# Two graph layers: the features' pairs start 136 numbers apart instead of 129, and the sums of a PSUM bank 136 words apart instead of 129

## The chip, the cores and the metric

The kernel runs on one core of a Trainium2 chip. The metric is the device time of one execution in microseconds (us), as the median of several executions. The engines are TensorE (PE: matmuls, with PEld for the loading of its weights), VectorE (DVE), ScalarE (ACT), GpSimd (POOL) and SyncE (SP); POOL, SP and ACT also issue the transfers.

## The reference

`x` is 8192 rows of 128 numbers, `adj` an 8192 by 8192 matrix of integers, of which about one in a thousand is 1 and the others are 0.

```python
h = jnp.maximum(_layernorm(x, axis=-1), 0.0)
x = x + _L0_gnn_ref(h, adj, L0_gnn_a)
h = jnp.maximum(_layernorm(x, axis=-1), 0.0)
x = x + _L1_gnn_ref(h, adj, L1_gnn_w1, L1_gnn_w2, L1_gnn_w3, L1_gnn_bias)
```

`_L0_gnn_ref` is an attention over neighbours: the scores are `leaky_relu(h @ a[:128] + (h @ a[128:]).T)`, put to minus infinity where `adj` is not above 0, followed by a softmax along each row and a product with `h`. `_L1_gnn_ref` adds up `(adj == k) @ (V @ wk)` for k of 1, 2 and 3, and a bias.

## The kernel before

All work of interest is in `fast_layers`. The 8192 target nodes are cut into 8 blocks (index `i`) of 1024, the 8192 source nodes into 64 groups of 128 (index `j`). One **unit** is one block and two groups; there are 256 units (32 per block), and `UNITS` lists them in the order in which all engines walk through them. The position of a unit in its block is `pos`.

For a unit `n`:

- POOL issues the load of its piece of the adjacency matrix (L1065, `load(n)`), 32-bit integers in memory and bytes in `a8`. At most `FLIGHT` = 12 loads are on their way: load n+12 is issued once load n has landed. `a8` has `KEPT` = 36 places, so load n also waits until unit n-36 is done with its place.
- DVE makes the weights of the attention, `both[n % 3]`, in two instructions of 1024 numbers (L1128, `masks(n)`), once the load has landed and PE has used the buffer of unit n-3. Every weight is a pair of fp16 numbers that lie next to each other: `hi` (index 1) and `lo` (index 0).
- PE multiplies (`weigh(n)`, L1437 to L1474): for both groups `j`, and for each of the eight target tiles `t`, three matmuls add to the sum `acc(i, t)`.

The features `h` that PE multiplies with also stand as two fp16 numbers each, a head and a tail: `ef[:, j, 0, :]` and `ef[:, j, 1, :]`. Each of these is a row of `D1` = 129 numbers, 128 features and one that adds up the softmax's denominator. They are the moving operand (128x129), `hi` and `lo` the loaded weights (128x128):

```python
nc.tensor.matmul(acc(i, t), hi, ef[:, j, 0, :], ...)   # L1459
nc.tensor.matmul(acc(i, t), hi, ef[:, j, 1, :], ...)   # L1461
nc.tensor.matmul(acc(i, t), lo, ef[:, j, 0, :], ...)   # L1463
```

A unit so has 16 of each of the three lines, and the 256 units have 4096 of each. All of `ef` lies in one tile, `factors` (named `fp_ef` in the profile), packed: row (j, k) starts at number 129 x (2j + k) of its partition. The sums lie in PSUM, three to a bank (`PART` = 3): sum t starts at word 129 x (t % 3) of its bank.

In the first block (i = 0), `ef` is still being written: ACT (L952, L954) and DVE (L1280, `value_tails`) make it in pieces, and PE also adds up the mean of `h` there with `ef` as the weights (L1471, four matmuls a unit).

After each block, DVE's `finish(i)` (L1153 to L1176) reads the sums, divides them and adds `x`. It stands in DVE's order behind the masks of `pos` 4 of the second block and of `pos` 2 of every later one. ACT and DVE then normalise the rows, and PE turns and projects them at `pos` 14 and 16 (L1500, L1508). In a unit that is `direct`, PE also adds the second layer's products of this unit (L1490, `add_near`, eight matmuls of 128x512), and DVE looks the unit's integers over (L1137). There are 112 such units, most of them in the later blocks.

When all units are done, PE works through the second layer's other products (L1518), with the adjacency bytes loaded again, and turns the results back (L1544). The tiles `oT` and `rows` of this part lie in the first 32768 bytes of `factors`.

Each engine runs its own stream in program order, and semaphores alone tie them. No scheduler and no planner is at work.

Of the kernel before, what the change touches and what calls it, by code (L numbers as in the profile page):

```python
# [18 lines left out]
P = 128  # L19
N = 8192  # L20
D = 128
NT = N // P
WB = 1024
NB = N // WB
TB = WB // P
# [3 lines left out]
NPAIR = NT // 2  # L29
MP = NB * NG // 2  # L30
D1 = D + 1
CH = 4
NCH = NT // CH
LC = 8
H = NB // 2
KC = LC // CH
NLC = NT // LC
# [26 lines left out]
PART = 3  # L64
# [4 lines left out]
F16 = mybir.dt.float16  # L69
# [160 lines left out]
def scores_phase(nc, name, ident, ones, x, a2, h, h1c, h2c, mean_h, h1b=None):  # L230


    with Phase(nc, name) as ph:
# [3 lines left out]
        total = ph.sb("total", [P, LC, D])  # L237
        hT = ph.sb("hT", [D, 2, CH * P])
        pT = ph.ps("pT", [D, 2, CH * P])
        pH = ph.ps("pH", [P, 2, 512])  # L240
        pB = ph.ps("pB", [P, 2, CH * P]) if h1b is not None else None
        pM = ph.ps("pM", [P, 512])
# [5 lines left out]
        with nc.Block() as block:  # L248
            def on_pe(pe, normed):
                pe.wait_ge(a_wide, 3)  # L250
                for k in range(NCH + 1):
                    if k < NCH:
                        pe.wait_ge(normed, (k + 1) * CH)
                        pe.sem_inc(norm_seen, 1)
# [34 lines left out]
            def dve_step(dve, k):  # L289
                if k == 0:  # L290
                    nc.vector.memset(h[:, :, D:D1], 1.0).then_inc(mean_out, 1)
                if k < NCH:
# [128 lines left out]
def general_attention(nc, x, adjG, h, h2c, h1b, mb, mean_h, x1):  # L421

    with Phase(nc, "at") as ph:
# [7 lines left out]
        acc = ph.ps("acc", [P, TB, 512])  # L431
        num = ph.sb("num", [P, TB, D1])
        alone, den, inv = (ph.sb(n, [P, TB]) for n in ("alone", "den", "inv"))
# [14 lines left out]
        with nc.Block() as block:  # L448
# [34 lines left out]
            def _(dve):  # L483
# [3 lines left out]
                with dve.Fori(0, NB) as i:  # L487
# [22 lines left out]
                    dve.wait_ge(p_used[1], (i + 1) * NPAIR + 1)  # L510
                    nc.vector.tensor_copy(num[:, :, :], acc[:, :, 0:D1]).then_inc(drained, 1)
                    dve.wait_ge(drained, i + 2)
# [18 lines left out]
            def _(pe):  # L531
                def step(i, q, b, first):
                    pe.wait_ge(p_ready[b], i * NPAIR + q + 2)
                    for t in range(TB):
                        last = nc.tensor.matmul(acc[:, t, 0:D1], pw[:, b, t * P:(t + 1) * P],
                                                h[:, bass.ds(q * 2 + b, 1), :].squeeze(1), start=first, stop=False,
# [153 lines left out]
def general_layers(nc, ident, ones, x, adjG, a2, ws, bias, x1, out):  # L690

    with Phase(nc, "ge") as ph:
        with Phase(nc, "g0") as p0:
            h = p0.sb("h", [P, NT, D1])
            h1c, h2c = p0.sb("h1c", [P, NT]), p0.sb("h2c", [P, NT])
# [23 lines left out]


def pairs_of(factors):
    return factors[:, :].rearrange("p (t k d) -> p t k d", t=NT, k=2)


def fast_layers(nc, ident, x, adjG, a2, a_rows, w1, bias, a8d, rise_row, part_row, x1, out, bad):
# [8 lines left out]
    with Phase(nc, "fp") as ph:  # L734
        spread_ok = ph.sb("spread_ok", [P, 1])
        mean_h = ph.sb("mean_h", [P, D])
        factors = ph.sb("ef", [P, NT * 2 * D1], F16)
        rise = ph.sb("rise", [P, 2, WB])
        a8 = ph.sb("a8", [P, KEPT, UNIT], F8)
        both = ph.sb("both", [P, MASKS, 2, WB, 2], F16)  # L740
# [32 lines left out]
        bank = ph.ps("bank", [P, 8, 512])  # L773
# [39 lines left out]
        x1h = x1.rearrange("(s c t p) d -> s p c t d", p=P, t=4, s=2)  # L813
        ot = out.rearrange("(s c t p) d -> s p c t d", p=P, t=4, s=2)
        ef = pairs_of(factors)
        tiles = x.rearrange("(t p) d -> p t d", p=P)
        across = rise[:, 1, 0:2 * D].rearrange("p (k d) -> p k d", k=2)
# [12 lines left out]
            return 16 * (n // FLIGHT + 1)  # L830

        def acc(i, t):
            return bank[:, 3 * (i % 2) + t // PART, t % PART * D1:(t % PART + 1) * D1]

        def side(i, k):
            return bank[:, 3 * (i % 2) + k, :]
# [10 lines left out]
        with nc.Block() as block:  # L847
# [258 lines left out]
            def _(dve):  # L1106
# [46 lines left out]
                def finish(i):  # L1153
                    dve.wait_ge(masks_used, (i + 1) * UB)
                    side3 = 3 * (i % 2)
                    nc.vector.tensor_copy(den[:, 0:2 * PART].rearrange("p (k q) -> p k q", k=2),
                                          bank[:, side3:side3 + 2, 0:PART * D1].rearrange("p k (q d) -> p k q d", d=D1)
                                          [:, :, :, D]).then_inc(weighed, 1)
                    nc.vector.tensor_copy(den[:, 2 * PART:TB],
                                          bank[:, side3 + 2, 0:(TB - 2 * PART) * D1].rearrange("p (q d) -> p q d", d=D1)  # L1160
                                          [:, :, D]).then_inc(weighed, 1)
                    dve.wait_ge(weighed, i * WEIGH + 2)
                    nc.vector.tensor_scalar(alone[:, :], den[:, :], 0.0, None, ALU.is_equal).then_inc(weighed, 1)
                    dve.wait_ge(weighed, i * WEIGH + 3)
                    nc.vector.tensor_tensor(den[:, :], den[:, :], alone[:, :], ALU.add).then_inc(weighed, 1)
                    dve.wait_ge(weighed, i * WEIGH + 4)
                    nc.vector.reciprocal(inv[:, :], den[:, :]).then_inc(weighed, 1)
                    dve.wait_ge(x_in, (i + 1) * 16)
                    for t in range(TB):
                        nc.vector.scalar_tensor_tensor(out=xin[:, t, :], in0=mean_h[:, :], scalar=alone[:, t:t + 1],  # L1170
                                                       in1=xin[:, t, :], op0=ALU.mult, op1=ALU.add).then_inc(fin, 1)
                    dve.wait_ge(weighed, (i + 1) * WEIGH)
                    for t in range(TB):
                        dve.wait_ge(fin, i * FIN + t + 1)
                        nc.vector.scalar_tensor_tensor(out=xin[:, t, :], in0=acc(i, t)[:, 0:D], scalar=inv[:, t:t + 1],  # L1175
                                                       in1=xin[:, t, :], op0=ALU.mult, op1=ALU.add).then_inc(fin, 1)  # L1176
# [183 lines left out]
                for n in range(NU):  # L1360
                    i, pos, p = UNITS[n]
# [22 lines left out]
                    if i:  # L1384
# [11 lines left out]
                        if pos == 18:  # L1396
                            tails(i - 1)
                finish(NB - 1)
                dve.wait_ge(checked, NDIRECT)
                check_again(0)  # L1400
# [269 lines left out]
def graph_layers(nc, x, adjG, a2, a_rows, w1, w2, w3, bias, out):  # L1670
    x1 = nc.dram_tensor("x1_scratch", (N, D), F32, kind="Internal").ap()
    a8d = nc.dram_tensor("a8_scratch", (NB * NG, P, GW), U8, kind="Internal").ap()
    rise_row = nc.dram_tensor("rise_scratch", (NT, P), F32, kind="Internal").ap()
    part_row = nc.dram_tensor("part_scratch", (NB, D, 2, 512), F32, kind="Internal").ap()
    with Phase(nc, "top") as ph:
        bad = ph.sb("bad", [P, 1], I32)
        ident = ph.sb("ident", [P, P])
        fast_layers(nc, ident, x, adjG, a2, a_rows, w1, bias, a8d, rise_row, part_row, x1, out, bad)
        refused = nc.values_load(bad[0:1, 0:1], min_val=0, max_val=1)
        with nc.If(refused > 0):  # L1680
            clear_semaphores(nc)
            with Phase(nc, "gc") as constant:
                ident, ones = constants(nc, constant)
                general_layers(nc, ident, ones, x, adjG, a2, [w1, w2, w3], bias, x1, out)
# [25 lines left out]
```

## Time and profile before

| | us |
|---|---|
| median of 3 runs | 1249.84 (1249.8 to 1250.3) |
| the profiled execution | 1248.69 |
| its span, first to last instruction | 1246.9 |
| PE busy | 1216.6 (98%) |
| PEld busy | 968.3 |
| DVE busy | 910.2 (73%) |
| ACT busy | 166.1 |
| POOL busy | 144.9 |

The span is the time from the first instruction to the last; the profiled execution's own time is 1.8 us longer, and the runs' median 1.15 us longer again. A busy share is an average over the whole program. A matmul's duration is much longer than the time until the next one starts, since matmuls are pipelined: what a stream of them costs is read from start to start. The granted clock of TensorE was 1.00 in nearly every stretch, which is its 2.4 GHz level.

### The profile page before, as it was taken

Reading aid. Unit: us, or ns where it says so; the run is one execution under the profiler, and the core shown is the slowest. Engines: PE = TensorE matmul, PEld = TensorE weight load, DVE = VectorE, ACT = ScalarE, POOL = GpSimd, SP = SyncE. Lnnn points to the kernel's source line nnn. Section 1 sums busy time; section 2 is a strip of 40 time slices with the busy share of each in tenths; the row PEclk is TensorE's granted clock in tenths of the full one; section 3 lists DMA queues with packets and bytes.
Section 4 is the critical chain, followed back from the end, with each engine's and each line's share of the span. In section 5 each row is a group of like instructions: output and inputs, shape, how many; then the busy total and the mean of one; then the engine's idle time right before and its main releaser. Section 6 shows DMA issues by size and latency. Waiting matters only on the chain.

```text
span 1246.9 us, 33861 instructions
## 1 busy us (share of the span) xinstructions
PE 1216.6 (98%) x14866; PEld 968.3 (78%) x14866; DVE 910.2 (73%) x1281; ACT 166.1 (13%) x562; POOL 144.9 (12%) x271
## 2 busy tenths in 40 slices
PE   6899999999999999999999999999999999999997
PEld 5799999989989988888888888888788544444443
DVE  9899998897897788778877787778677554553322
ACT  7580030020021002001100120001100100000000
POOL 3211111111111111111111111100000000000000
PEclk9999999999999999999999999999999999999999
DMA  9999999999999999999999998831110673953402
GB/s 189 119 179 166 177 174 174 177 184 174 166 178 161 148 151 160 148 138 158 140 135 123 149 118 91 77 44 35 36 36 2 207 266 109 367 215 137 168 35 69
DMA packets 105863, 177.06 MB, mean 142 GB/s; under 512 B 8608, under 2 KB 41568, under 8 KB 105712
## 3 DMA queue, kind: packets, MB, share of 16 engines
q0 software_dynamic: 38944, 75.06, 56.0%
q1 hardware_dynamic: 39520, 79.74, 18.7%
q10 hardware_dynamic: 27248, 20.06, 5.3%
q8 instruction: 119, 1.95, 0.6%
q14 instruction: 32, 0.26, 0.1%
HBM read 326.31 MB, written 49.84 MB: 302 GB/s over the span
## 4 chain that ended last, share of the span: by engine, by line
PE 77%; DVE 2%; issue 0%; ACT 0%; DVEq 0%
PE fp_bank L1518 19%; PE fp_bank L1490 15%; PE fp_bank L1461 14%; PE fp_bank L1459 14%; PE fp_bank L1463 14%; DVE fp_seen L1148 1%; PE fp_bank L1508 1%; PE fp_bank L1544 1%; PE fp_bank L1500 0%; DVE fp_both L1128 0%; DVE fp_ef L1423 0%; DVE fp_xin L1175 0%; ACT fp_values L946 0%; DVE fp_ef L1428 0%; DVEq L1147 0%
## 5 line engine op out<-in xcount | busy, mean ns | idle before, releaser
L1128 DVE SCALAR_TENSOR_TENSOR fp_both<-fp_rise,fp_pair,fp_a 128x1024 f32<-128x1024 f32 x511 | 630.6, 1281 | 168.7 <-issue 167.3
L1459 PE MATMUL fp_bank<-fp_ef,fp_both 128*128 128x129 f16 x4096 | 715.2, 219 | 7.7 <-DVE fp_both L1128 4.9
L1461 PE MATMUL fp_bank<-fp_ef,fp_both 128*128 128x129 f16 x4096 | 715.7, 223 | 0.0
L1463 PE MATMUL fp_bank<-fp_ef,fp_both 128*128 128x129 f16 x4096 | 715.1, 218 | 0.0
L1459 PEld LDWEIGHTS fp_bank<-fp_ef,fp_both 128*128 128x128 f16 x4096 | 396.7, 97 | 22.7 <-issue 9.2
L1461 PEld LDWEIGHTS fp_bank<-fp_ef,fp_both 128*128 128x128 f16 x4096 | 399.2, 97 | 13.2
L1463 PEld LDWEIGHTS fp_bank<-fp_ef,fp_both 128*128 128x128 f16 x4096 | 407.9, 100 | 0.0
L1065 POOL DMA_DIRECT2D fp_a<-in_adjG x256 | 136.0, 534 | 679.2 <-DMA fp_a<-in_adjG 370.9
L1490 PE MATMUL fp_bank<-fp_a,fp_values 128*128 128x512 fp8e4 x896 | 211.6, 379 | 0.0
L1518 PE MATMUL fp_bank<-fp_a,fp_values 128*128 128x512 fp8e4 x832 | 183.2, 379 | 0.0
L1518 PEld LDWEIGHTS fp_bank<-fp_a,fp_values 128*128 128x128 f16 x832 | 81.4, 98 | 94.3
L1490 PEld LDWEIGHTS fp_bank<-fp_a,fp_values 128*128 128x128 f16 x896 | 83.1, 98 | 79.3
L1148 DVE SCALAR_TENSOR_TENSOR fp_seen<-fp_a,fp_seen 128x1024 int32<-128x1024 int32 x52 | 63.7, 1225 | 49.9 <-DMA fp_a<-a_scratch 48.3
L1137 DVE SCALAR_TENSOR_TENSOR fp_seen<-fp_a,fp_seen 128x512 int32<-128x512 int32 x112 | 76.7, 685 | 0.0
L1518 PE MATMUL fp_bank<-fp_both,fp_values 128*128 128x512 fp8e4 x320 | 72.3, 379 | 0.0
L905 ACT ACTIVATE fp_part<-fp_bank,fp_bcol,fp_unscale 128x512 f32<-128x512 f32 x14 | 10.1, 775 | 386.4 <-PE fp_bank L1490 386.4
L1518 PEld LDWEIGHTS fp_bank<-fp_both,fp_values 128*128 128x128 f16 x320 | 31.3, 98 | 37.8
L1148 DVE SCALAR_TENSOR_TENSOR fp_seen<-fp_both,fp_seen 128x1024 int32<-128x1024 int32 x20 | 24.5, 1225 | 21.9 <-DMA fp_both<-a_scratch 21.1
L911 ACT ACTIVATE fp_tmp<-fp_xin 128x128 f32<-128x128 f32 x56 | 16.5, 297 | 124.5 <-DVE fp_xin L1175 124.5
L1423 DVE SCALAR_TENSOR_TENSOR fp_ef<-fp_bank,fp_unscale,fp_a 128x512 f32<-128x512 f32 x14 | 10.4, 750 | 30.7 <-PE fp_bank L1518 30.7
L1089 POOL DMA_DIRECT2D fp_ef<-x_scratch x2 | 3.4, 1706 | 243.2 <-DMA x_scratch<-fp_xin 166.7
L930 ACT ACTIVATE fp_tmp<-fp_xin,fp_shift,fp_rstd 128x128 f32<-128x128 f32 x64 | 25.5, 481 | 29.1 <-DVE fp_shift L1198 29.1
(125 smaller groups left out, 431.0 us busy)
## 6 DMA issues: line engine op xcount, KB each, us to landing
fp_a<-in_adjG POOLq DMA_DIRECT2D x256, 256.0 KB, 36.2
a_scratch<-fp_a SPq DMA_DIRECT2D x144, 256.0 KB, 25.4
fp_a<-a_scratch SPq DMA_DIRECT2D x52, 512.0 KB, 6.1
fp_both<-a_scratch SPq DMA_DIRECT2D x20, 512.0 KB, 7.1
fp_xin<-in_x ACTq DMA_DIRECT2D x8, 512.0 KB, 27.0
x_scratch<-fp_xin ACTq DMA_DIRECT2D x8, 512.0 KB, 26.7
fp_ef<-x_scratch POOLq DMA_DIRECT2D x2, 2048.0 KB, 18.3
out<-fp_ef ACTq DMA_DIRECT2D x16, 256.0 KB, 2.3
```

The costliest lines, as they stand in the source:

```text
L911: nc.scalar.activation(tmp[:, t, :], xin[:, t, :], ACT.Copy, accum_out=total[:, t:t + 1]).then_inc(added, 1)
L930: nc.scalar.activation(tmp[:, t, :], xin[:, t, :], ACT.Relu, bias=shift[:, t:t + 1], scale=rstd[:, t:t + 1]).then_inc(normed, 1)
L1065: pool.dma_start(a8[:, n % KEPT, :].bitcast(U8), adjG[i * NG + p // 2, :, p % 2 * 2:p % 2 * 2 + 2, :].rearrange("p t w -> p (t w)")).then_ ...
L1128: nc.vector.scalar_tensor_tensor(out=both[:, n % MASKS, jj, :, :].rearrange("p w k -> p (w k)").bitcast(F32), in0=rise[:, i % 2, :], scala ...
L1137: nc.vector.scalar_tensor_tensor(out=seen[:, 0:UNIT // 4], in0=a8[:, n % KEPT, :].bitcast(I32), scalar=OTHER_BITS, in1=seen[:, 0:UNIT // 4 ...
L1148: nc.vector.scalar_tensor_tensor(out=seen[:, :], in0=again[f % SLOTS][:, i % H, :, :].rearrange("p j w -> p (j w)") .bitcast(I32), scalar= ...
L1459: nc.tensor.matmul(acc(i, t), hi, ef[:, j, 0, :], start=fresh, stop=False, skip_group_check=True)
L1461: nc.tensor.matmul(acc(i, t), hi, ef[:, j, 1, :], start=False, stop=False, skip_group_check=True)
L1463: last = nc.tensor.matmul(acc(i, t), lo, ef[:, j, 0, :], start=False, stop=False, skip_group_check=True)
L1490: last = nc.tensor.matmul(near(half), vw[:, j, k, :], a8[:, n % KEPT, at:at + 512], start=(first and jj == 0 and k == 0), stop=False, skip ...
L1508: last = nc.tensor.matmul(side(i, k)[:, q * P:(q + 1) * P], hT[:, k, q * P:(q + 1) * P], wt[:, :], start=True, stop=True)
L1518: last = nc.tensor.matmul(chunk(c), vw[:, g * GT + jj, k2, :], again[f % SLOTS][:, k, jj, half * 512:(half + 1) * 512], start=(fresh and j ...
```

## The change

`ef` gets rows of 136 numbers, of which 129 are used as before, so that row (j, k) starts at number 136 x (2j + k). In bytes the rows start 272 apart instead of 258. The tile grows from 33024 to 34816 bytes a partition, and the tiles allocated behind it lie 1792 bytes further on. In PSUM, sum t starts at word 136 x (t % 3) of its bank; three sums then take 408 of the bank's 512 words. The two copies of `finish` that collect the denominators follow. Every instruction has the operands, sizes and place in the order that it had; only addresses differ.

```diff
+DE = 136
 ...
 def pairs_of(factors):
-    return factors[:, :].rearrange("p (t k d) -> p t k d", t=NT, k=2)
+    return factors[:, :].rearrange("p (t k d) -> p t k d", t=NT, k=2)[:, :, :, 0:D1]
...
-        factors = ph.sb("ef", [P, NT * 2 * D1], F16)
+        factors = ph.sb("ef", [P, NT * 2 * DE], F16)
...
         def acc(i, t):
-            return bank[:, 3 * (i % 2) + t // PART, t % PART * D1:(t % PART + 1) * D1]
+            return bank[:, 3 * (i % 2) + t // PART, t % PART * DE:t % PART * DE + D1]
...
-                                          bank[:, side3:side3 + 2, 0:PART * D1].rearrange("p k (q d) -> p k q d", d=D1)
+                                          bank[:, side3:side3 + 2, 0:PART * DE].rearrange("p k (q d) -> p k q d", d=DE)
                                           [:, :, :, D]).then_inc(weighed, 1)
                     nc.vector.tensor_copy(den[:, 2 * PART:TB],
-                                          bank[:, side3 + 2, 0:(TB - 2 * PART) * D1].rearrange("p (q d) -> p q d", d=D1)
+                                          bank[:, side3 + 2, 0:(TB - 2 * PART) * DE].rearrange("p (q d) -> p q d", d=DE)
                                           [:, :, D]).then_inc(weighed, 1)
```

## Rows read from the trace of the kernel before

**Rows 1.** The page's chain that ended last: shares by engine, then by line.
```profile
PE 77%; DVE 2%; issue 0%; ACT 0%; DVEq 0%
PE fp_bank L1518 19%; PE fp_bank L1490 15%; PE fp_bank L1461 14%; PE fp_bank L1459 14%; PE fp_bank L1463 14%; DVE fp_seen L1148 1%; PE fp_bank L1508 1%; PE fp_bank L1544 1%; PE fp_bank L1500 0%; DVE fp_both L1128 0%; DVE fp_ef L1423 0%; DVE fp_xin L1175 0%; ACT fp_values L946 0%; DVE fp_ef L1428 0%; DVEq L1147 0%
```

**Rows 2.** Blocks 0, 1, 2, 7: busy PE, PEld, DVE, ACT, POOL; clock, DMA share, GB/s.
```profile
45.00:135.00 90.00, 85.70 (x1538) 85.23 (x1539) 87.10 (x86) 36.13 (x123) 15.48 (x29) 1.00 1.06 163
135.00:235.30 100.30, 98.47 (x1628) 95.46 (x1626) 88.29 (x97) 13.00 (x47) 15.93 (x30) 1.00 1.06 175
235.30:341.00 105.70, 105.23 (x1626) 97.29 (x1624) 89.43 (x99) 13.16 (x48) 16.47 (x31) 1.00 1.06 177
...
831.00:977.40 146.40, 146.40 (x1884) 119.00 (x1881) 100.34 (x117) 14.61 (x50) 0.00 (x0) 1.00 0.09 27
```

**Rows 3.** The three lines one by one: duration ns min/median/max, first and last start.
```profile
L1459 PE MATMUL fp_bank<-fp_ef,fp_both x4096: 217/219/231, 45.1 to 977.1; 128*128 128x129 f16 x196
L1461 PE MATMUL fp_bank<-fp_ef,fp_both x4096: 221/223/225, 45.1 to 977.2; 128*128 128x129 f16 x196
L1463 PE MATMUL fp_bank<-fp_ef,fp_both x4096: 217/218/221, 45.2 to 977.2; 128*128 128x129 f16 x196
L1461 PEld LDWEIGHTS fp_bank<-fp_ef,fp_both x4096: 96/97/99, 45.1 to 977.1; 128*128 128x128 f16 x196
L1463 PEld LDWEIGHTS fp_bank<-fp_ef,fp_both x4096: 97/99/103, 45.1 to 977.2; 128*128 128x128 f16 x196
```

**Rows 4.** Timeline of all engines inside a unit: start us, us, engine, line.
```profile
746.92 0.22 PE L1459 MATMUL fp_bank<-fp_ef,fp_both 128*128 128x129 f16 x1
...
746.97 0.22 PE L1461 MATMUL fp_bank<-fp_ef,fp_both 128*128 128x129 f16 x1
746.98 0.10 PEld L1463 LDWEIGHTS fp_bank<-fp_ef,fp_both 128*128 128x128 f16 x1
747.03 0.22 PE L1463 MATMUL fp_bank<-fp_ef,fp_both 128*128 128x129 f16 x1
```

**Rows 5.** Chain in order of time: start us, us, what.
```profile
911.83 1.73 PE fp_bank L1490 x8
...
938.77 1.73 PE fp_bank L1490 x8
...
1059.02 155.40 PE fp_bank L1518 x720
```

**Rows 6.** PE's waits at L1459, up to 100 us (first two), and after.
```profile
PE fp_bank L1459 <- issue: 2.7, 3, 1.2
PE fp_bank L1459 <- DVE fp_both L1128: 2.1, 3, 1.0
...
PE fp_bank L1459 <- DVE fp_both L1128: 2.9, 3, 1.8
```

**Rows 7.** L1459 alone up to 69.9 us: PE busy and count, PEld busy and count.
```profile
0.00:69.90 69.90, 19.71 (x112) 10.83 (x112) 1.00 1.06 157
```

**Rows 8.** DVE's timeline around the first `finish`.
```profile
147.59 2.48 DVE L1128 SCALAR_TENSOR_TENSOR fp_both<-fp_rise,fp_pair,fp_a 128x1024 f32<-128x1024 f32 x2 [0.28 <-issue]
...
153.16 2.15 DVE L1175 SCALAR_TENSOR_TENSOR fp_xin<-fp_bank,fp_inv,fp_xin 128x128 f32<-128x128 f32 x8
155.23 4.86 DVE L1128 SCALAR_TENSOR_TENSOR fp_both<-fp_rise,fp_pair,fp_a 128x1024 f32<-128x1024 f32 x4
```

**Rows 9.** Counts up to a time: loads (L1065), masks (L1128), matmuls (L1459).
```profile
0.00:334.85 334.85, 57.91 (x109) 1.00 1.06 171
...
0.00:343.80 343.80, 237.13 (x194) 1.00 1.06 171
...
0.00:350.75 350.75, 270.62 (x1553) 150.39 (x1553) 1.00 1.06 171
```

**Rows 10.** POOL's timeline: the next load's issue, the 110th.
```profile
336.35 0.53 POOL L1065 DMA_DIRECT2D fp_a<-in_adjG  x1 [3.12 <-DMA fp_a<-in_adjG]
```

**Rows 11.** The writing of the tails, by line: count, busy us, mean ns, idle before.
```profile
L1280 DVE TENSOR_TENSOR fp_ef<-fp_values,fp_ef 128x1032 f16<-128x1032 f32 (+2 forms) x10 | 10.1, 1013 | 1.8 <-ACT fp_values L954 1.8
```

## The prediction

> **What bounds the kernel now.** I read the chain that ended last first. It is PE nearly throughout, and the three lines of `weigh` (L1459, L1461, L1463) have 14% of the span each [rows 1]. The stretches say the same block by block: from block 2 on PE is busy for all but half a microsecond, and so is set by its own instructions; in blocks 0 and 1 it has gaps of 4.3 and 1.8 us, where DVE is nearly as full (87.1 of 90.0 us in block 0) [rows 2]. The clock is 1.00 in all of these, so no part of the time hangs on it. The transfers' share is at 1.06 up to block 2 and then falls to 0.09: the loads run at their own limit early and far ahead later.
>
> The next view is each of the three lines by itself. They have the same shape, 128x129 fp16 against 128x128 weights, and the same count, 4096. Yet L1461's matmul takes 223 ns in the median and the others 219 and 218, with hardly any overlap (221 to 225 against 217 to 221, one end of L1459 at 231 aside) [rows 3]. The timeline shows the same from start to start: L1461 begins 0.05 us after L1459, but L1463 0.06 us after L1461 [rows 4]. So every third matmul holds the array some nanoseconds longer.
>
> What sets L1461 apart is in the code. Its moving operand is `ef[:, j, 1, :]`, which starts at byte 258 x (2j + 1): always 2 bytes past a multiple of 4. L1459 and L1463 read `ef[:, j, 0, :]`, from byte 516 x j, always a multiple of 4, while its place modulo 16 walks through 0, 4, 8 and 12 with j. Since their durations keep to 217 to 221 ns all the same, the finer place costs nothing that can be seen; what costs is the odd half word. The sums begin at words 0, 129 and 258 of a bank for all three lines alike, so the place in PSUM can't be what tells L1461 from the others.
>
> **The change part by part.**
>
> *The rows of `ef` 272 bytes apart.* Now every row starts at a multiple of 16, and L1461 stands as L1459 and L1463 do. Its price has three readings. By the medians it is 223 less 219 or 218, so 4 to 5 ns. By whole units: six direct units lie between 911.83 and 938.77 us, 26.94 / 6 = 4.490 us each, and of that eight L1490 matmuls of 512 columns take 8 x 155.40 / 720 = 1.727 us [rows 5]. What is left, 2.763 us, is 48 matmuls. A matmul of 512 columns takes 215.8 ns, 2.5 more than 512 / 2.4; with the same 2.5 on 129 columns one takes 56.25 and 48 take 2.700 us. The 0.063 us over, put on 16 L1461s, is 3.9 ns each. So the bounds are 3.9 and 5 ns; I take 4.6, nearer to the medians, which are of the line itself. That is 16 x 4.6 = 73.6 ns a unit, and 256 x 73.6 ns = 18.8 us in all.
>
> The page of the Trainium skill "TensorE: Matmul & The Clock Gate", section "Wait — 56ns, not 53.3ns?", gives start to start as columns / 2.4 GHz plus about 2.5 ns, with no term for where an operand starts. For 129 columns that is 56.25 ns, so a unit would be 2.70 us for any address; the trace has 2.763, so something is there that the rule leaves out, and rule and row together don't say what. The page "SBUF — State Buffer", section "Operand start alignment", calls a 16-bit operand at 2 bytes past a multiple of 4 legal, and says of its runs that they timed nothing.
>
> *Where the gain doesn't reach the end.* A faster PE gains nothing over a stretch that ends with PE waiting for DVE. Up to 100 us PE waits six times in `weigh`, 4.8 us in all [rows 6]; the last of these waits ends at unit 7, since exactly 112 = 7 x 16 of L1459 have started by 69.9 us [rows 7]. So 7 units are lost. After that there are three waits of 2.9 us together, at the `finish` of blocks 0, 1 and 2 [rows 6]. There DVE, from the end of a given unit of PE, has a chain of fixed length: the masks at 147.59, `finish` until 155.31, then the next masks at 155.23 + 2.48 us [rows 8]. PE has two buffers of masks and one unit under way to cover it. The units which PE does meanwhile, 3, 4 and 3 of them, end in a wait, so their gain is lost, 10 in all. With 17 of 256 units lost, 239 x 73.6 ns = 17.6 us remain. From block 3 on PE doesn't wait at L1459 at all, so the cover is there.
>
> *Is DVE able to follow?* The two masks of a unit cost 4.86 - 2.48 = 2.38 us where they run without a pause [rows 8], against 2.763 - 0.074 = 2.69 us for the shortest unit that PE can have then. Block 0 is the tight place: DVE is busy for 87.1 of its 90.0 us [rows 2], and 25 units sooner by 73.6 ns leave 88.2. It holds, the more so as busy time counts the end of a mask and the start of the next twice.
>
> *Are the loads able to follow?* They keep their pace, since up to block 3 they wait for their own queue. The 98th load (n = 97) has landed when the 110th is issued, at 336.35 us [rows 9, 10]. Its masks begin shortly before 343.8 us, with the 194th L1128 (two a unit, less one in unit 0), and its matmuls shortly before 350.75 us, with the 1553rd L1459 [rows 9]. By then 81 units count, so the masks come 81 x 73.6 ns = 6.0 us earlier, and 343.8 - 336.35 - 6.0 = 1.4 us of lead remain there, about the least of any unit. Behind this stand another 350.75 - 343.8 - 2.48 = 4.5 us, for which the masks are ready before PE takes them. So the loads cost nothing, by a small margin.
>
> *The sums 136 words apart.* Sums at word 0 of a bank (t = 0, 3, 6) and at words 129 and 258 come in turn within the same 217 to 221 ns of L1463 [rows 3]. So nothing on PE, and `finish` reads as many numbers with another step. At nothing.
>
> *The writing of `ef`, and the tiles moved by 1792 bytes.* ACT and DVE write as many numbers as before. DVE's ten instructions for the tails take 10.1 us in all [rows 11], three of them ahead of unit 7, where they count; a tenth more or less on each would be 0.3 us. No row shows either, so at nothing, with 0.3 us on both sides. And 1792 is a multiple of 64, so no moved tile changes its place within 64 bytes. After the last unit, the rest of the program starts from PE's end and moves with it.
>
> The sum is 1248.69 - 17.6 = 1231.1 us for a profiled execution, and with the 1.15 us by which the runs' median lies above it, 1249.84 - 17.6 = **1232.2 us**.
>
> **The rivals.**
>
> *The time belongs to the weights.* L1461's long step is also the one in which the weights of L1463 are loaded, from 746.98 us [rows 4], and those are `lo`, which change from `hi`. That load takes 99 ns in the median, L1461's own 97 [rows 3]. If `lo` is what costs, nothing moves: 1249.8 us. For it speaks that trace and code can't part the two, as both occur in the same step. Against it, going from `lo` back to `hi` in the next step costs nothing, and `lo` starts on a multiple of 4 where `hi` doesn't. (By the rule of columns alone of the Trainium skill's page "TensorE: Matmul & The Clock Gate", the address would do nothing either, and the time would be this rival's.)
>
> *The loads come too late.* If faster consumption delays loads through what else is on the queues, the lead of 1.4 + 4.5 us is used up around units 77 to 112, and at most what was won by then is lost, 6.0 us: 1232.2 + 6.0 = 1238.2 us. Later the lead returns.
>
> *Slower: rows that all start alike collide.* Now the two reads of a step, `ef` and the weights, start in one place modulo 16 bytes, where before they varied. If such reads met in one bank of the memory, L1459 and L1463 would take L1461's step as well, and L1461 keep its own: 8192 x 4.6 ns = 37.7 us more, 1287.5 us. It decides from 2.3 ns on each of those 8192, which then eats 4096 x 4.6 ns. Against it: of the rows that L1459 reads one j in four starts on a multiple of 16 already, as does one in four of L1463's, whose durations all end at 221 ns [rows 3]: there is no slow quarter.
>
> **How the numbers follow.** The forecast has a chance of 0.74, the late loads 0.07, the weights 0.14, the collision 0.05. A measurement of this kernel can tell about 0.2% (2.5 us) from no change. So faster is 0.81, same 0.14, slower 0.05. The range starts at 1229.5 us, near to what all 256 units at 5 ns would give (20.5 us: 1229.3), and ends at 1238.5 us, which holds the late loads and the lower price of 3.9 ns (239 x 16 x 3.9 = 14.9 us: 1234.9). It leaves out the two last cases, 0.19.
>
> **What would show it.** L1461's median falls from 223 to 218 or 219 ns, and L1463's weight load from 99 to 97. A direct unit of block 7 lasts 4.42 us instead of 4.49. Block 6 ends up 2.4 us shorter (32 x 73.6 ns), block 0 by 1.8 us; the waits at L1459 grow from 7.7 to about 9 us; L1518 keeps 155.40 us for its 720. If L1461 stays at 223 ns, the address was not the cause, and if it falls but the span doesn't, the gain is in DVE's or the loads' waits.

## The result, and the profile after

The changed kernel takes 1238.97 us (median of 6 runs, 1238.06 to 1242.38) against 1250.27 us of the kernel before in 6 runs (1249.8 to 1251.58). The ratio is 0.9913, with a 95% interval of 0.9901 to 0.9926. That is 11.3 us less. The forecast was 17.6 us less, 1232.2 us, and the range ended at 1238.5 us, half a microsecond too early. The profiled execution took 1238.48 us, its span is 1236.9 us, 10.0 less than before.

In the changed file every line number of `weigh` is one higher. The three lines of [rows 3] now read (duration ns min/median/max, first and last start us):

```profile
L1460 PE MATMUL fp_bank<-fp_ef,fp_both x4096: 217/220/231, 45.5 to 966.8; 128*128 128x129 f16 x196
L1462 PE MATMUL fp_bank<-fp_ef,fp_both x4096: 217/220/220, 45.5 to 966.9; 128*128 128x129 f16 x196
L1464 PE MATMUL fp_bank<-fp_ef,fp_both x4096: 218/220/220, 45.6 to 967.0; 128*128 128x129 f16 x196
```

The line that stood out doesn't any more: 223 ns became 220. But the other two went up, from 219 and 218 to 220. The three medians add up to 660 ns before and after, so the durations by themselves show no gain at all. What shows it is the first and the last start: the matmuls of `weigh` spanned 45.1 to 977.2 us before and span 45.5 to 967.0 us now, 932.2 and 921.5, which is 10.7 us less.

The chain in order of time has the answer to [rows 5] (start us, us, what; L1491 is the L1490 of before, L1519 the L1518):

```profile
902.20 1.73 PE fp_bank L1491 x8
...
924.43 1.73 PE fp_bank L1491 x8
...
1048.73 155.40 PE fp_bank L1519 x720
```

These are five direct units in 22.23 us, 4.446 us each instead of 4.490, while the 720 matmuls behind still take 155.40. A unit won 0.044 us, not 0.074.

PE's waits in `weigh`, up to 100 us and after, answer to [rows 6]:

```profile
PE fp_bank L1460 <- issue: 2.8, 3, 1.2
PE fp_bank L1460 <- DVE fp_both L1129: 2.3, 3, 1.2
...
PE fp_bank L1460 <- DVE fp_both L1129: 3.3, 3, 2.0
```

They stand at the same six and three places and grew from 7.7 to 8.4 us together.

Below, "steps" are the times in ns from the start of one matmul of `weigh` to the start of the next, as means over all units from unit 8 on, worked out from the starts in the trace of the profiled execution; steps of 75 ns and more (waits, other work between, stretches of a lower clock) are left out. The first is from the head's matmul with `hi` to the next, the second from that of the tail, the third from that with `lo`. Before they were 56.2, 60.7, 55.9, together 172.8. After they are 56.6, 56.7, 56.7, together 170.0.

### The profile page after: what moved, and what is told of

Same layout as the page of the kernel before. It is cut to its first block, busy times and chain, and to the rows that moved or that the text cites. A ratio compares the mean times of both kernels' runs of the same rounds, so it can differ in the third digit from the quotient of the medians.

```text
span 1236.9 us, 33861 instructions
## 1 busy us (share of the span) xinstructions
PE 1205.5 (97%) x14866; PEld 957.2 (77%) x14866; DVE 909.2 (74%) x1281; ACT 166.1 (13%) x562; POOL 145.0 (12%) x271
## 3 DMA queue, kind: packets, MB, share of 16 engines
q0 software_dynamic: 38944, 75.06, 56.2%
## 4 chain that ended last, share of the span: by engine, by line
PE 77%; DVE 2%; issue 0%; ACT 0%; DVEq 0%
PE fp_bank L1519 19%; PE fp_bank L1491 15%; PE fp_bank L1460 14%; PE fp_bank L1464 14%; PE fp_bank L1462 14%; DVE fp_seen L1149 1%; PE fp_bank L1509 1%; PE fp_bank L1545 1%; PE fp_bank L1501 0%; DVE fp_both L1129 0%; DVE fp_ef L1424 0%; DVE fp_xin L1176 0%; ACT fp_values L947 0%; DVE fp_ef L1429 0%; DVEq L1148 0%
## 5 line engine op out<-in xcount | busy, mean ns | idle before, releaser
L1460 PE MATMUL fp_bank<-fp_ef,fp_both 128*128 128x129 f16 x4096 | 704.3, 220 | 8.5 <-DVE fp_both L1129 5.6
L1464 PE MATMUL fp_bank<-fp_ef,fp_both 128*128 128x129 f16 x4096 | 704.3, 220 | 0.0
L1462 PE MATMUL fp_bank<-fp_ef,fp_both 128*128 128x129 f16 x4096 | 704.3, 220 | 0.0
L1491 PE MATMUL fp_bank<-fp_a,fp_values 128*128 128x512 fp8e4 x896 | 211.7, 379 | 0.0
L1519 PE MATMUL fp_bank<-fp_a,fp_values 128*128 128x512 fp8e4 x832 | 183.2, 379 | 0.0
L1519 PEld LDWEIGHTS fp_bank<-fp_a,fp_values 128*128 128x128 f16 x832 | 81.4, 98 | 94.3
L1491 PEld LDWEIGHTS fp_bank<-fp_a,fp_values 128*128 128x128 f16 x896 | 83.2, 98 | 79.3
L1519 PE MATMUL fp_bank<-fp_both,fp_values 128*128 128x512 fp8e4 x320 | 72.3, 379 | 0.0
L1519 PEld LDWEIGHTS fp_bank<-fp_both,fp_values 128*128 128x128 f16 x320 | 31.3, 98 | 37.8
```

What stands on the lines that cost most here:

```text
L1460: nc.tensor.matmul(acc(i, t), hi, ef[:, j, 0, :], start=fresh, stop=False, skip_group_check=True)
L1462: nc.tensor.matmul(acc(i, t), hi, ef[:, j, 1, :], start=False, stop=False, skip_group_check=True)
L1464: last = nc.tensor.matmul(acc(i, t), lo, ef[:, j, 0, :], start=False, stop=False, skip_group_check=True)
L1491: last = nc.tensor.matmul(near(half), vw[:, j, k, :], a8[:, n % KEPT, at:at + 512], start=(first and jj == 0 and k == 0), stop=False, skip ...
L1519: last = nc.tensor.matmul(chunk(c), vw[:, g * GT + jj, k2, :], again[f % SLOTS][:, k, jj, half * 512:(half + 1) * 512], start=(fresh and j ...
```

## The experiments

The places below are bytes modulo 16 of the heads' and the tails' rows in `factors`, whose own address is a multiple of 64. The median and the ratio to the kernel before (95% interval), taken on the same chip, come with each run. The tiles behind `ef` (among them `both`, with the weights) start at a multiple of 64 bytes in the kernels before and changed.

| run | heads, tails | columns | steps | sum | us | ratio |
|---|---|---|---|---|---|---|
| before | 4j, 4j + 2 | 129 | 56.2, 60.7, 55.9 | 172.8 | 1250.1 to 1250.8 | |
| changed | 0, 0 | 129 | 56.6, 56.7, 56.7 | 170.0 | 1238.97 | 0.9913 (0.9901 to 0.9926) |
| rows_only | 0, 0 | 129 | 56.7, 56.7, 56.7 | 170.0 | 1240.26 | 0.9920 (0.9904 to 0.9937) |
| sums_only | 4j, 4j + 2 | 129 | 56.6, 60.7, 55.9 | 173.2 | 1252.02 | 1.0016 (1.0006 to 1.0025) |
| rows_130 | 8j, 8j + 4 | 129 | 56.0, 60.3, 55.8 | 172.1 | 1248.55 | 0.9984 (0.9974 to 0.9993) |
| all_odd | 2, 2 | 129 | 57.5, 57.5, 57.5 | 172.4 | 1249.56 | 0.9995 (0.9986 to 1.0005) |
| heads_odd | 4j + 2, 4j + 4 | 129 | 56.6, 58.5, 56.9 | 172.0 | 1248.09 | 0.9978 (0.9968 to 0.9989) |
| order_swapped | 4j, 4j + 2 | 129 | 56.1, 56.2, 60.7 | 173.0 | 1251.32 | 1.0006 (0.9996 to 1.0016) |
| rows_132 | 0, 8 | 129 | 55.9, 60.3, 55.9 | 172.1 | 1247.81 | 0.9976 (0.9967 to 0.9986) |
| all_eight | 8, 8 | 129 | 56.7, 56.7, 56.7 | 170.0 | 1240.17 | 0.9922 (0.9905 to 0.9938) |
| all_four | 4, 4 | 129 | 56.6, 56.7, 56.7 | 170.0 | 1239.48 | 0.9917 (0.9900 to 0.9934) |
| heads_eight | 8, 0 | 129 | 55.9, 55.9, 58.4 | 170.1 | 1238.83 | 0.9913 (0.9896 to 0.9929) |
| rows_132_pad | 0, 8 | 129 | 55.9, 60.3, 55.9 | 172.1 | 1247.60 | 0.9979 (0.9969 to 0.9989) |
| heads_eight_pad | 8, 0 | 129 | 55.9, 55.9, 58.4 | 170.1 | 1240.33 | 0.9918 (0.9901 to 0.9934) |
| before_pad | 4j, 4j + 2 | 129 | 56.2, 60.7, 55.9 | 172.8 | 1250.52 | 0.9997 (0.9988 to 1.0007) |
| cols_130 | 0, 0 | 130 | 56.6, 56.7, 56.7 | 170.0 | 1239.28 | 0.9915 (0.9899 to 0.9932) |
| short_tail | 0, 0 | 129, 128, 129 | 56.7, 55.8, 56.7 | 169.1 | 1237.46 | 0.9901 (0.9883 to 0.9919) |
| cols_136 | 0, 0 | 136 | 59.2, 59.1, 59.2 | 177.5 | 1268.04 | 1.0143 (1.0126 to 1.0160) |
| cols_130_rows_132 | 0, 8 | 130 | 55.9, 60.3, 55.9 | 172.1 | 1247.81 | 0.9976 (0.9966 to 0.9987) |
| cols_128_rows_132 | 0, 8 | 128 | 55.8, 55.8, 55.8 | 167.5 | 1232.79 | 0.9853 (0.9836 to 0.9870) |

### One half of the change alone

**rows_only** against the changed kernel: the sums go back to 129 words (here and in the two copies of `finish`).

```diff
+DS = 129
...
-            return bank[:, 3 * (i % 2) + t // PART, t % PART * DE:t % PART * DE + D1]
+            return bank[:, 3 * (i % 2) + t // PART, t % PART * DS:t % PART * DS + D1]
```

> The rows of ef 136 numbers apart, the sums of a bank 129 words apart as before. In the changed kernel all three lines start 56.7 ns apart, 170.0 ns for the three, where before it was 56.2, 60.7 and 55.9, 172.8 for the three. Every theory of mine puts that down to the rows of ef: the time is that of the changed kernel, 1239 us (within 1.5 us), and 170.0 ns. The rival, that the place of the sums has a part in it, gives something in between: up to 1250 us and up to 172.8 ns.

**sums_only**: the same with `DE = 129` and `DS = 136`.

> The sums of a bank 136 words apart, the rows of ef 129 numbers apart as before. If the place of the sums does nothing, the time is that of the kernel before, 1250 us, and the three lines start 56.2, 60.7 and 55.9 ns after each other. If it is what slowed L1459 and L1463 from 56.2 and 55.9 to 56.7 ns, they show 56.7 here too while L1461 stays at 60.7, which is 174.1 ns for the three and 1255 us.

The rows alone give 170.0 ns and the whole gain. The sums alone give none; with the old rows they even made the first step 0.4 ns longer, and the time 0.16% (0.06 to 0.25%), so their place is not quite nothing there. With the new rows no difference shows (170.0 in rows_only and in the changed kernel).

### What the odd start costs

**rows_130** is `DE = 130` with `DS = 136`: rows at multiples of 4 bytes. **all_odd** begins `ef` one number later:

```diff
-    return factors[:, :].rearrange("p (t k d) -> p t k d", t=NT, k=2)[:, :, :, 0:D1]
+    return factors[:, 1:1 + NT * 2 * DE].rearrange("p (t k d) -> p t k d", t=NT, k=2)[:, :, :, 0:D1]
...
-        factors = ph.sb("ef", [P, NT * 2 * DE], F16)
+        factors = ph.sb("ef", [P, NT * 2 * DE + 2], F16)
```

> The rows of ef 130 numbers (260 bytes) apart, all at multiples of 4 bytes but only one in four at a multiple of 16; the sums 136 words apart. Theory A: 129 columns take 56.7 ns in a stream wherever they start at a multiple of 4, and an odd start adds 2.8 ns, which before was shown as 4 to 5 ns on L1461 and given back on its neighbours. Then 56.7 ns for each of the three and 1239 us. Theory B: rows at multiples of 16 cost L1459 and L1463 0.5 and 0.8 ns each in the changed kernel, and the odd start alone 4.6 ns. Then about 56 ns for each of the three, 168.3 for the three, and 1233 us.

> As the changed kernel, but all of ef begins one number (2 bytes) later, so that every row starts 2 bytes past a multiple of 16 and all three lines read an odd start. Theory A (2.8 ns for each odd start): 59.5 ns each, 178.4 for the three, 3824 x 8.4 ns = 32 us more than 1239, so 1271 us. Theory B (4.6 ns each): 60.7 each, 182 for the three, 1285 us. Theory C, that what costs is the change between an odd and an even place from one matmul to the next and not the odd start: nothing more than in the changed kernel, 56.7 ns each and 1239 us.

Both took my cause away. With rows at multiples of 4, no row is odd any more, and L1463 (the L1461 of before) still stands out (duration ns, rows_130):

```profile
L1461 PE MATMUL fp_bank<-fp_ef,fp_both x4096: 217/218/232, 46.4 to 976.0; 128*128 128x129 f16 x196
L1463 PE MATMUL fp_bank<-fp_ef,fp_both x4096: 220/222/224, 46.4 to 976.1; 128*128 128x129 f16 x196
L1465 PE MATMUL fp_bank<-fp_ef,fp_both x4096: 217/218/220, 46.5 to 976.2; 128*128 128x129 f16 x196
```

Of the 2.8 ns that the three can win, 0.7 go with the odd start and 2.1 remain. And with all rows odd but alike, three odd starts cost 2.4 ns together, no more than one did before. Neither 2.8 nor 4.6 ns per odd start (theories A and B) nor a cost of the change between odd and even alone (C) describes that. One thing was not held, though: `ef` is 4 bytes longer in all_odd and in heads_odd below, which puts the tiles behind it, the weights among them, 32 bytes past a multiple of 64, and in no other run. No run parts that from the odd start.

**heads_odd** (`DE = 137`, begun one number later) makes two odd starts in three; **order_swapped** is the kernel before with `lo x head` ahead of `hi x tail`.

> As the changed kernel, but the rows are 137 numbers apart and all begin one number later: the heads (read by L1459 and L1463) start 2 bytes past a multiple of 4, the tails (L1461) at a multiple of 4. Two odd starts in three instead of the one of the kernel before. Theory A: 170.0 + 2 x 2.8 = 175.6 ns for the three, 21 us more than 1239, so 1260 us. Theory B: 170 + 2 x 4.6 = 179.2 ns, 1274 us. Theory C (the change of place costs, twice in every three matmuls as in the kernel before): 172.8 ns, 1250 us.

> The kernel before (rows of 129, sums 129 words apart), with L1461 and L1463 in swapped order: hi x head, lo x head, hi x tail. If the odd start of the tails' row is what costs, the long step is now that from the third matmul to the next first one, with about 60.7 ns, and the others show about 56; the three take 172.8 ns and the time is 1250 us. If the loading of lo is what costs, the long step is the first, in which lo is loaded. If the shown lengths of the neighbours depend on the place in the three and not on the row, 56.2 and 55.9 stay where they are.

Two odd starts cost less than one (172.0 against 172.8). Sorted by j, the starts in these traces also tell the four places of a row apart. In the kernel before, heads at 0, 4, 8 and 12 with tails 2 bytes on take 172.7, 172.7, 172.7 and 173.1 ns for the three: the finer place does nearly nothing there, as long as the tail keeps its distance. In heads_odd, (2, 4) takes 171.5, (6, 8) 171.8, (10, 12) 171.9 and (14, 0) 172.9, so there it does. rows_130 has 172.0 to 172.3 at its two places, (0, 4) and (8, 12). In order_swapped the long step moved to the third place, behind the tail's matmul, while the weights `lo` are loaded for the second. So the long step belongs to the tail's row, and not to the weights, the rival that the trace of before couldn't part from it. The longer weight load goes with the step as well: in order_swapped the load of `hi` behind the tail's matmul has the 99 ns in the median, and that of `lo` 97.

### Rows that stand alike

**rows_132** is `DE = 132`; **all_eight** and **all_four** are the changed kernel with `ef` begun 4 or 2 numbers later (and 32 numbers more in the tile); **heads_eight** is `DE = 132` begun 4 numbers later. In all of them `DS = 136`.

> The rows of ef 132 numbers (264 bytes) apart: heads at a multiple of 16 bytes, tails 8 bytes past one. With rows 130 apart (multiples of 4) the three lines still took 172.1 ns, with all rows 2 bytes past a multiple of 16 they took 172.4 (57.5 each), and with all at multiples of 16 170.0. Theory D, that what costs is that head and tail stand at different places modulo 16: about 172.1 ns for the three with the excess on L1461, 1248.5 us. Theory E, that each row off a multiple of 16 costs 0.8 ns, as in the run with all rows 2 bytes late: 170.8 ns and 1242 us. Theory F, that multiples of 8 are enough: 170.0 ns and 1239 us.

> Rows 136 numbers apart and all of ef 8 bytes later (the tile is 64 bytes longer, so that the tiles behind keep their place modulo 64): every row 8 bytes past a multiple of 16. Theory D (only a difference between head and tail costs): 56.7 ns each, 170.0, 1239 us. Theory E (each row off 16 costs 0.8): 57.5 each, 172.5, 1249 us. Theory F (multiples of 8 are enough): 170.0 and 1239 us.

> As the one before, with all of ef 4 bytes later instead of 8. Theory D: 170.0 ns for the three and 1239 us, as head and tail stand alike. Theory E: 57.5 ns each and 1249 us. Theory F, in which a row has to start at a multiple of 8: 172 to 172.5 ns and about 1249 us.

> Rows 132 numbers apart and all of ef 8 bytes later: heads 8 bytes past a multiple of 16, tails at a multiple of 16, the reverse of the first of these four. Theory D: 172.1 ns for the three; in the run with odd heads the excess stood on L1463 instead of L1461 where the head was at 14 and the tail at 0 modulo 16, so I expect it on L1463 here too. 1248.5 us. Theory E: two rows in three off 16, 171.7 ns and 1246 us. Theory F: 170.0 ns and 1239 us.

Rows 4 or 8 bytes past a multiple of 16 cost nothing where head and tail stand alike; so the gain doesn't come from the multiples of 16. Theories E and F are out. Theory D holds for three of the four and fails at the last: heads at 8 with tails at 0 are unlike and yet cost 0.1 ns where heads at 0 with tails at 8 cost 2.1. The long step is where D put it, the third (58.4 ns), but the two others, at 55.9, give nearly all of it back. In the chain, a direct unit of rows_132 (first two rows) takes 4.48 us and one of all_eight (last two) 4.44:

```profile
932.10 1.73 PE fp_bank L1492 x8
936.58 1.73 PE fp_bank L1492 x8
```

```profile
902.25 1.73 PE fp_bank L1492 x8
906.69 1.73 PE fp_bank L1492 x8
```

heads_eight also shows how little one line's duration tells. Its medians are 218, 218 and 219, each below the 220 of the changed kernel, and its three matmuls take as long together (170.1 ns from start to start against 170.0):

```profile
L1461 PE MATMUL fp_bank<-fp_ef,fp_both x4096: 217/218/232, 45.5 to 967.2; 128*128 128x129 f16 x196
L1463 PE MATMUL fp_bank<-fp_ef,fp_both x4096: 217/218/220, 45.5 to 967.2; 128*128 128x129 f16 x196
L1465 PE MATMUL fp_bank<-fp_ef,fp_both x4096: 218/219/222, 45.6 to 967.3; 128*128 128x129 f16 x196
```

### The place of the weights

Between rows_132 and heads_eight the tile `both` also differed, at 64 and at 0 modulo 128 bytes. Three runs move only the tiles behind `ef`, each by 64 bytes: rows_132, heads_eight and the kernel before with 32 numbers more in `factors`.

> Rows 132 numbers apart (heads at multiples of 16 bytes, tails 8 past one), as in the run of that name, with the tile of ef 64 bytes longer, so that all tiles behind it, both among them, lie 64 bytes further. Theory G (the place of the rows alone decides): as that run, 172.1 ns for the three lines and 1248 us. Theory H (the place of the weights in both against that of the rows decides): 170.0 ns and 1239 us.

> Heads 8 bytes past a multiple of 16, tails at one, as in the run heads_eight, with both and the other tiles behind 64 bytes further. Theory G: as that run, 170.1 ns for the three and 1239 us. Theory H: about 172.1 ns and 1248 us.

> The kernel before (rows of 129 numbers, sums 129 words apart), with the tile of ef 64 bytes longer and nothing else. Theory G: 172.8 ns for the three and 1250 us. Theory H: the 64 bytes alone give a part of the gain, down to 170.0 ns and 1239 us.

Each has the steps of the run that it comes from, to 0.02 ns. Theory H is out: a move of the weights by 64 bytes changes nothing, and the two layouts differ by their rows alone. Moves by less than 64 bytes were not tried apart from the rows.

### What a matmul of 129 columns costs

**cols_130** multiplies one column more, which is zero and whose sum is never read:

```diff
-    return factors[:, :].rearrange("p (t k d) -> p t k d", t=NT, k=2)[:, :, :, 0:D1]
+    return factors[:, :].rearrange("p (t k d) -> p t k d", t=NT, k=2)[:, :, :, 0:D1 + 1]
...
-            return bank[:, 3 * (i % 2) + t // PART, t % PART * DE:t % PART * DE + D1]
+            return bank[:, 3 * (i % 2) + t // PART, t % PART * DE:t % PART * DE + D1 + 1]
...
+                nc.vector.memset(ef[:, :, :, D1:D1 + 1], 0.0).then_inc(padded, 1)
```

The two instructions that write `ef` keep to its 129 numbers, and PE waits once, ahead of all, for the zeros.

**cols_136** does it with all seven that are left. **short_tail** takes the 129th column from the tail's matmul alone:

```diff
-                            nc.tensor.matmul(acc(i, t), hi, ef[:, j, 1, :], start=False, stop=False,
+                            nc.tensor.matmul(acc(i, t)[:, 0:D], hi, ef[:, j, 1, 0:D], start=False, stop=False,
```

> As the changed kernel, but every matmul of the three lines multiplies 130 columns of ef instead of 129; the 130th is zero (one more fill of 128 numbers on VectorE at the start) and its sum is never read. 56.7 ns are 136 cycles of 2.4 GHz; 512 columns take 215.8 ns, 518 cycles. If an odd count of columns is served as the next even one, 130 columns take those same 56.7 ns and the time stays at 1239 us. If a column more is a cycle more, 57.1 ns each, 12288 x 0.42 ns = 5 us more, 1244 us.

> As the changed kernel, but L1461's matmul of the tails takes 128 columns instead of 129, which leaves the tail of the softmax's weights out of the denominators (the features themselves keep it). If an odd count is served as the next even one, it saves two cycles, 0.83 ns, of 4096 matmuls, of which 239 units in 256 count: 3.2 us, 1235.8 us. If a column is a cycle, half of that: 1237.4 us. If it is the mix of 129 and 128 that counts, nothing: 1239 us.

> As the changed kernel, but every matmul of the three lines multiplies 136 columns, the last seven of zeros. 129 and 130 columns took 56.7 ns, 128 took 55.8. If a row is paid by pairs of numbers (a pair is a cycle of 1.2 GHz) and three cycles on top, 136 columns take 68 + 3 = 71 cycles, 59.2 ns: 3824 x 3 x 2.5 ns = 29 us more, 1268 us. If it is paid by pieces of 16 bytes, of which 129 and 136 columns both touch 17, it stays at 56.7 ns and 1239 us.

A stream of matmuls costs 55.83 ns each at 128 columns, 56.67 at 129 and at 130, 59.17 at 136. In cycles of 1.2 GHz (0.833 ns) these are 67, 68, 68 and 71: one for every two columns begun, and three more. So the 129th column is paid as two. short_tail is 3.2 us shorter in `weigh` (918.2 us against 921.5) as expected, and with 1237.46 us the shortest of the kernels that compute all features in full; its interval overlaps that of the changed kernel, and it leaves the tails out of the denominators. By its median alone, 1.5 us below the changed kernel's, half the saving (1237.4 us) would fit better; what decides for the whole 0.83 ns is the step of 55.8 ns in the trace and the 3.2 us of `weigh`.

### When unlike rows cost

**cols_130_rows_132** and **cols_128_rows_132** are the costly layout, heads at 0 and tails at 8, with 130 and with 128 columns in all three matmuls. The sums of cols_130_rows_132 stand 132 words apart instead of 136.

> Rows 132 numbers apart (heads at multiples of 16 bytes, tails 8 past one), sums 132 words apart, and 130 columns in each of the three matmuls, the 130th of zeros. If the odd count of 129 has a part in the cost of unlike rows, it goes: 170.0 ns for the three and 1239 us. If not (the places alone, or the 17 pieces of 16 bytes): 172.1 ns as with 129 columns, 1248 us.

> Rows 132 numbers apart, and 128 columns in each of the three matmuls, which leaves the denominators of the softmax out (their place is filled from the last feature's sums). Three matmuls of 128 columns take 3 x 55.8 = 167.5 ns where rows stand alike. If unlike rows cost by their places alone, 2.1 ns more come on top: 169.6 ns, 1237.4 us. If they cost only where a row's 17 pieces of 16 bytes leave a matmul no spare time, nothing comes on top: 167.5 ns, 1229.4 us (239 units in 256 counted).

An even count doesn't help: 172.1 ns as with 129. With 128 columns the cost of unlike rows is gone altogether: 167.5 ns, three times 55.8. The chain shows the direct unit at 4.41 us (cols_128_rows_132):

```profile
899.52 1.73 PE fp_bank L1492 x8
903.93 1.73 PE fp_bank L1492 x8
```

So the place alone doesn't decide either; it matters at 129 and 130 columns and not at 128. The time, 1232.79 us, is 3.4 us more than expected. In the profiled execution about 2 us of that lie behind `weigh` and 2 in it, both at stretches of a lower granted clock (last section), and in `weigh` PE waits for masks a seventh time.

The reason is open. My guess was that a row is read in pieces of 16 bytes: one of 129 or 130 numbers touches 17 pieces at these places, and if a piece took four of the cycles above, 17 would take 68, just what the columns take, and nothing would be left to take up a change of place; with 128 columns the three rows' pieces (16 + 17 + 16, 196 cycles) would stay below the columns' 201. The two runs came out as this guess has it, but no run shows such pieces or their rate, and it doesn't explain three rows of the table: heads at 8 with tails at 0 are free, rows at 2 that stand alike cost a cycle each (57.5 ns; the moved weights are a rival there), and odd heads cost less than odd tails. What is shown is the table.

## Why the prediction was wrong

**That L1461's step was the loss, and that the rows of `ef` were its cause, was right.** It fell into line (its median at 220 ns, though, not at the forecast 218 or 219; the weight loads at 98 for all three lines, not 97), the gain came, and it came from the rows and not from the sums (rows_only, sums_only). The 0.9% are more than four times what a measurement can tell from no change.

**The price was mis-sized: 4.6 ns for each L1461, where 2.8 ns were to be had.** This one term carries the whole error: 239 x 16 x 2.8 ns = 10.7 us, and `weigh` became 10.7 us shorter. Both ends of its bounds were wrong.

- The upper one, 4 to 5 ns, was the difference of one line's duration to its neighbours' [rows 3]. It takes the neighbours' 218 and 219 ns for what a matmul costs when nothing is wrong. They were not that: behind the long step PE started the next two sooner than in the even stream of the changed kernel, 55.9 and 56.2 ns against 56.7, and gave back 1.3 of 4.05 ns. In a stream only the sum over the repeated group counts.
- The lower one, 3.9 ns, was reckoned from such a sum, 2.763 us for 48 matmuls, but against a floor of 56.25 ns for 129 columns, worked out from matmuls of 512 columns, of fp8 numbers at that, as columns / 2.4 GHz + 2.5 ns. The floor is 56.67 ns, since an odd column costs as much as two (cols_130: 130 columns take 56.67 as well). With it the same sum gives (2.763 - 48 x 0.05667) us / 16 = 2.7 ns, close to what was measured. The Trainium skill's page "TensorE: Matmul & The Clock Gate", section "Wait — 56ns, not 53.3ns?", has columns / 2.4 GHz + 2.5 ns; the runs agree at 128, 130 and 136 columns (55.8, 56.7, 59.2 ns) and not at 129, where it gives 56.25 and they show 56.67.

The trace of before held a sign of this: L1463's 55.9 ns from start to start were less than my own floor for 129 columns.

**The cause I gave, the odd half word, was wrong for most of the gain.** I reasoned that the place modulo 16 walks through 0, 4, 8 and 12 and shows no effect. The trace sorted by j bears the walk out (172.7 to 173.1 ns). But head and tail walk together and always stand 2 bytes apart, so that walk never tried rows that are unlike by something else, or alike. rows_130 and rows_132 have no odd row and keep 2.1 of the 2.8 ns. Had the change been to 130 or 132, the same reasoning would have forecast the same gain, and there would have been 1.6 to 3.0 us. That the change went to 136, where the rows also stand alike, was luck as far as this reasoning goes.

**Where the gain is lost: right.** From the first start of a block to its last, blocks 0 to 3 won 1.17, 1.30, 1.25 and 1.28 us and blocks 4 to 7 won 1.42 to 1.43 each, which is all of 32 x 16 x 2.8 ns = 1.43. What the first four miss is 0.72 us, the gain of 16 units; the forecast had 17. The waits at L1459 grew to 8.4 us instead of 9, since each unit won less.

**The loads: right, with more room.** By the landings in the trace, the least lead of a load over its masks fell from 8.0 us to 4.2, at unit 105. With 73.6 ns a unit instead of 44.8, for the 89 units that count by then, it would by my estimate have been 4.2 - 89 x 0.0288 = 1.6 us.

**The sums' place, the writing of `ef`, the moved tiles at nothing: right** in this kernel (rows_only, before_pad), though with the old rows the sums' place is worth 0.4 ns for the three (sums_only). The first matmul of `weigh` came 0.4 us later and the part behind `weigh` took 0.25 us more, both within what they vary by from run to run; 10.7 - 0.4 - 0.25 is the 10.0 us of the spans.

**The rivals.** The weights: out by the result and by order_swapped. The late loads: didn't occur. The collision of rows that start alike: didn't occur either; alike at 0, 4 or 8 they are without a cost, and only alike at 2 (all_odd) they cost 2.4 ns for the three. The time is 0.5 us beyond the range, whose upper end held the late loads but, as its price term, only 3.9 ns.

## What to carry to other kernels

Read what a matmul costs from start to start over the whole repeated group, against a stream of the very same shape; a long step and its neighbours' short ones belong together, and durations of pipelined matmuls can keep their sum while the time falls. Let the fp16 rows that a stream of matmuls of 129 or 130 columns reads in turn stand at the same place modulo 16 bytes, and at a multiple of 4 (0, 4 and 8 were tried): from such a start, a spacing of a multiple of 8 numbers does it. Alike at 2 bytes was as slow as before (all_odd). A spacing of 130 or 132 numbers gave hardly anything here (rows_130, rows_132); 132 gave the whole gain only with the heads at 8 and the tails at 0 (heads_eight), so a layout between is best measured. Where a column can be spared, 128 in place of 129 saves 0.8 ns a matmul and makes the place indifferent in the layout tried.

## What the hardware showed that I had not expected

- A matmul's time at the 2.4 GHz level goes by pairs of columns: 55.83 ns at 128, 56.67 at both 129 and 130, 59.17 at 136 (cols_128_rows_132, cols_130, cols_136).
- The address of the moving operand's row costs up to 2.8 ns for three matmuls of 129 columns, and how the rows stand to each other counts: 170.0 ns for places (0, 0), (4, 4), (8, 8) and 170.1 for (8, 0), but 172.1 for (0, 8), 172.4 for (2, 2) with the weights moved by 32 bytes too, and 172.8 for (4j, 4j + 2).
- Behind `weigh` the same instructions took 269.7 to 270.2 us in ten of the twenty profiled executions and 271.2 to 271.9 in the other ten, and not by kernel: rows_132 had 271.3 and rows_132_pad 269.8. In exactly the longer ones the mean clock from 1005 to 1070 us is 0.97 instead of 1.00. Such a lower stretch comes after a wait of PE of 2.7 us, at the first turning back of results. In heads_eight_pad eight matmuls of 512 columns behind it took 2.88 us instead of 1.89, and the stretch shows a clock of 0.72, a mean over time at both levels, 2.4 and 1.2 GHz (PE's timeline; then busy time by stretch, its first numbers the stretch, its length and PE):

```profile
1022.07 1.12 PE L1546 MATMUL fp_bank<-top_ident,fp_ef 128*128 128x128 f32 x4 [2.67 <-DVE fp_ef L1425]
1022.98 2.88 PE L1520 MATMUL fp_bank<-fp_a,fp_values 128*128 128x512 fp8e4 x8
1025.69 1.89 PE L1520 MATMUL fp_bank<-fp_both,fp_values 128*128 128x512 fp8e4 x8
```

```profile
1020.00:1026.00 6.00, 3.93 (x14) 2.08 (x15) 3.33 (x5) 0.00 (x0) 0.00 (x0) 0.72 0.15 44
1026.00:1030.00 4.00, 4.00 (x22) 2.05 (x21) 1.35 (x2) 0.00 (x0) 0.00 (x0) 1.00 0.01 3
```

The kernels before and changed had the same wait in their profiled executions and kept a clock of 1.00 there, so this is part of the spread of about 1.5 us between runs and no part of the result. rows_only and cols_128_rows_132 show such a drop within `weigh` as well (a clock of 0.97 from 150 to 200 us in rows_only, around the wait at the first `finish`), and `weigh` is 1.8 us longer in rows_only than in the changed kernel at the same steps.
